# Running maxima stored to DRAM, and each tile's last rows gathered from there, in a two-layer graph network

## The edit

The scan's result, turned back to edges on partitions, is stored whole to `run_d` by SyncE, group by group. For each tile, GpSimd gathers the rows of `run_d` that its nodes end at, and TensorE transposes them. The index of a node's last edge is the number of destinations that are not above it, less one: GpSimd first gathers seven windows of 512 destinations (`tab_d`, float16), and VectorE counts in them, four nodes for each partition and window. Degrees are differences of these counts, so the degree products over `adj`, the picks and their copies go; a node's destination term is folded into `wc`.

```diff
 def turn(t):
-    return NG + 2 if t == NT - 1 else last_group(t)
+    return NG + 1 if t == NT - 1 else last_group(t)
...
 # SyncE
+                def store_run(g):
+                    sp.wait_ge(st_sb, g + 1)
+                    sp.dma_start(run_d[512 * g:512 * g + 512, :].rearrange("(p b) f -> p b f", b=4),
+                                 St[:, g % 2, :].rearrange("p (b f) -> p b f", f=F)).then_inc(run_st[g % 2], 16)
...
                 for k in range(NG + 5):
                     if 2 <= k < NG:
                         load_edges(k)
+                    if 2 <= k <= NG + 1:
+                        store_run(k - 2)
                     own_rows(k)
...
-                    for t in tiles(k, 9):
-                        store_scale(t)
+                    if k == 8:
+                        ends_out()
+                    if k == 9:
+                        ends_in()
+                    if k == 12:
+                        store_scale()
...
 # ScalarE
+            nc.scalar.activation(dst_t[:, :, :], dst_f[:, :, :], ACT.Identity, bias=low_c[:, 0:1]).then_inc(dst_f_ready, 1)
...
+            act.dma_start(tab_d[0:c3, 0:SB].rearrange("(c q) e -> q c e", q=P), dst_t[:, 0:BB - 1, :]).then_inc(tab_st, 16)
...
-                        nc.scalar.copy(aggT[:, bass.ds(at, W)], A_BANK[s % 2][:, 384:384 + W]).then_inc(ae_sb, 1)
...
 # GpSimd
+                def windows():
+                    pool.wait_ge(found_sb, 1)
+                    pool.wait_ge(tab_st, 16 * 5)
+                    for i in range(QB):
+                        pool.indirect_dma_start(window(i), None, tab_d[:, :],
+                                                bass.IndirectOffsetOnAxis(ap=first_i[:, i:i + 1], axis=0)).then_inc(l_agg[0], 16)
+
+                def ends_of(t):
+                    g = last_group(t)
+                    if t == 0:
+                        pool.wait_ge(index_sb, 2)
+                    if t >= 2:
+                        pool.wait_ge(turned, t - 1)
+                    for i in (g - 1, g):
+                        pool.wait_ge(run_st[i % 2], 16 * (i // 2 + 1))
+                    pool.indirect_dma_start(agg[0:size(t), t % 2, :], None, run_d[0:512 * (g + 1), :],
+                                            bass.IndirectOffsetOnAxis(ap=eidx[0:size(t), t:t + 1], axis=0)).then_inc(l_agg[t % 2], 16)
+
+                windows()
                 for g in range(RAW, NG):
                     gathers(g)
+                    for t in range(NT):
+                        if min(last_group(t) + LEAD, NG - 1) == g:
+                            ends_of(t)
...
 # VectorE
+            dve.wait_ge(nat_T, 6)
+            for i in range(QB):
+                last = nc.vector.tensor_scalar(junk_s[:, i, :], M1[:, 0:NS], node_n[:, i, 0:1], None, ALU.is_le, ALU.add, accum_out=first_n[:, i, :])
...
-                def pick(g):
...
-                    nc.vector.tensor_tensor(sel[:, g % 2, :, :, :], near, lasts, ALU.is_equal).then_inc(picked, 1)
+                def count(i):
+                    dve.wait_ge(l_agg[0], 16 * QB)
+                    for r in range(QN):
+                        last = nc.vector.tensor_scalar(junk_t[r % 2], window(i), node_m[:, i, r:r + 1], None, ALU.is_le, ALU.add,
+                                                       accum_out=count_n[:, i, r:r + 1])
...
-                    link(nc.vector.scalar_tensor_tensor(h, M0[:, 0:k], c0_c, hasB[:, 0:k], ALU.add, ALU.mult))
-                    link(nc.vector.tensor_tensor(h, h, M0[:, P:P + k], ALU.add))
-                    nc.vector.tensor_scalar(hid(t)[:, 0:k], h, b1_c, 0.0, ALU.add, ALU.max).then_inc(hid_sb, 1)
+                    nc.vector.tensor_scalar(hid(t)[:, 0:k], M0[:, 0:k], c0_c, 0.0, ALU.add, ALU.max).then_inc(hid_sb, 1)
...
 # TensorE
-                    pe.wait_ge(st_sb, g + 1)
-                    pe.wait_ge(picked, g + 1)
-                    for s in supers(g):
-                        o = A_BANK[s % 2]
-                        for u in range(2):
-                            b = s % 2 * 2 + u
-                            last = nc.tensor.matmul(o[:, 384:384 + WIDE * W].rearrange("p (n w) -> p n w", w=W), St[:, b * P:(b + 1) * P],
-                                                    sel[:, g % 2, u, s % 2, :].unsqueeze(1).broadcast_to([P, WIDE, W]),
-                                                    start=u == 0, stop=u == 1)
                         last.then_inc(ae_ps, 1)
...
-                    for h in range(NT):
-                        nc.tensor.matmul(M1[:, 0:k], ones_b[:, :], adj[:, h, c:c + k], start=h == 0, stop=h == NT - 1)
-                    nc.tensor.transpose(M1[:, P:P + k], x_rows(t)[0:k, :], ident[0:k, 0:k]).then_inc(deg_ps, 1)
+                    nc.tensor.transpose(M1[:, 0:k], agg[0:k, t % 2, :], ident[0:k, 0:k])
+                    nc.tensor.transpose(M1[:, P:P + k], x_rows(t)[0:k, :], ident[0:k, 0:k]).then_inc(turned, 1)
```

More of the change, by code:

```diff
@@ L47 @@
 CR = 8
-WIDE = 8
+QN = 4
+QB = -(-N // (QN * P))
+QW = 2 * SB
+MID = 2048
+LEAD = 6
+TILE = 2
+ROWS_PER = 125
 NODES = "a source node, which is below N"
@@ L131, in gnn_kernel @@
     run_d = dram("run_d", [EW, F])
+    tab_d = dram("tab_d", [NS, QW], mybir.dt.float16)
+    end_d = dram("end_d", [1, 1 + QN * QB * P])
     ctx = ExitStack()
@@ L166, in gnn_kernel @@
         ident = sb("ident", [P, P])
-        ones_b = sb("ones_b", [P, P], bf16)
-        one_r = sb("one_r", [1, 1])
         eps = sb("eps", [P, 1])
-        scale_c = sb("scale_c", [P, NT])
+        low_c = sb("low_c", [P, 1])
+        minus = sb("minus", [1, 1])
         large = sb("large", [P, 1], i32)
@@ L184, in gnn_kernel @@
         adj = adj_w[:, :].bitcast(bf16).rearrange("p (h n) -> p h n", n=AW)
-        (xin, xT, zs_s, dst_i, src_i, w_s, dst_f, src_f, hi_i, hi_f, lo_f, rel, key_f, ends_f, key3_f, key2_f, res,
-         wp_s, mask_s, io_i, num_i, num_f, dn_i, dn_f, bad, over, wd, wdT, ww_row, ww_res, ww_p, none_s) = carve(
+        (xin, xT, zs_s, dst_i, src_i, w_s, dst_f, src_f, hi_i, hi_f, lo_f, rel, key_f, ends_f, key2_f, res,
+         wp_s, mask_s, io_i, num_i, num_f, dn_i, dn_f, bad, over, wd, wdT, ww_row, ww_res, ww_p, none_s,
+         dst_t, after_b, junk_s, count_e, at_i) = carve(
             adj_w,
@@ L190, in gnn_kernel @@
             (i32, BB, SB), (i32, BB, SB), (f32, BB, SB), (f32, BB, SB), (f32, BB, SB), (i32, BB, SB), (f32, BB, SB),
-            (f32, BB, SB), (f32, BB, SB), (f32, BB, SB), (f32, BB, SB), (f32, BB, SB), (f32, BB, P), (f32, BB, SB),
+            (f32, BB, SB), (f32, BB, SB), (f32, BB, SB), (f32, BB, SB), (f32, BB, P), (f32, BB, SB),
             (bf16, 3, BB, SB), (bf16, BB, SB),
-            (i32, 512), (i32, BB), (f32, BB), (i32, BB), (f32, BB), (f32, 4, BB), (f32, 5), (f32, F), (f32, F),
-            (f32, F), (f32, F), (bf16, 3, F), (bf16, 2))
+            (i32, 512), (i32, BB), (f32, BB), (i32, BB), (f32, BB), (f32, 6, BB), (f32, 5), (f32, F), (f32, F),
+            (f32, F), (f32, F), (bf16, 3, F), (bf16, 2),
+            (f16, BB, SB), (f32, BB, P), (f32, QB, NS), (f32, BB), (i32, QB, QN))
         AREA = 15776
@@ L199, in gnn_kernel, with window @@
         area = sb("area", [P, AREA])
-        (aggT, xr, xTt, hasB, tmp, hT, pt, zr, scB, edge,
-         src_n, lo_n, key_n, key3_n, key2_n, gring, hot_l, hot_d, hot_x, S, St, mask, sel, i_key, i_hi, i_rel, quad, raw_w) = carve(
+        (aggT, xr, xaT, tmp, hT, pt, zr, eidx, i_hi, _, edge,
+         src_n, lo_n, key_n, key2_n, gring, hot_l, hot_d, hot_x, S, St, mask, i_key, quad, raw_w) = carve(
             area,
-            (f32, AW), (f32, F), (f32, P), (bf16, P), (f32, P), (f32, P), (bf16, 3, F), (f32, 2, P), (f32, P), (bf16, WR, 512),
-            (i32, 2, NS), (f32, 2, NS), (f32, 2, NS), (bf16, 2, 2 * NG), (bf16, NS + 1),
+            (f32, AW), (f32, F), (f32, 2, P), (f32, P), (f32, P), (bf16, 3, F), (f32, 2, P), (i32, NT), (bf16, NT + 1), (f32, 26),
+            (bf16, WR, 512),
+            (i32, 2, NS), (f32, 2, NS), (f32, 2, NS), (bf16, NS + 1),
             (f32, GR * 4, F),
             (bf16, HR, 2, P), (bf16, HR, 2, COLS), (bf16, HR, NT + 1),
-            (f32, 2, 512), (f32, 512), (bf16, MR, 512), (f32, 2, 2, 2, W),
-            (f16, COLS + 1), (bf16, NT + 1), (bf16, W + 1), (bf16, 4, 3 * F), (f32, 1024))
+            (f32, 2, 512), (f32, 2, 512), (bf16, MR, 512),
+            (f16, COLS + 1), (bf16, 4, 3 * F), (f32, 1024))
+        agg = aggT[:, MERGED:MERGED + 2 * F].rearrange("p (a f) -> p a f", f=F)
+        node_n, node_m, first_n, count_n = carve(hT, (f32, QB, QN), (f32, QB, QN), (f32, QB, 1), (f32, QB, QN))
+        first_i = tmp[:, 0:QB].bitcast(i32)
+        end_n, end_i, part_i, deg, prev = carve(pt.rearrange("p a f -> p (a f)").bitcast(f32), (f32, NT), (i32, NT), (i32, NT), (f32, NT), (f32, NT))
+        junk_t = [b.rearrange("p a b -> p (a b)").bitcast(f16) for b in (xaT, agg)]
+        def window(i):
```

(168 more changed lines are left out.)

29 lines of the change are left out of this document (11 added, 18 removed).

## What the kernel has to compute

```python
Wd, Ws, ww = (Wm[:H], Wm[H:2 * H], Wm[2 * H])
msgs = z[edge_dst] @ Wd + z[edge_src] @ Ws + edge_weight[:, None] * ww[None, :] + bm
agg = segment_max(msgs, edge_dst, num_segments=n)
agg = where(deg[:, None] > 0, agg, 0)
hidden = relu(z @ W1a + agg @ W1b + b1)
x = layernorm(x + hidden @ W2 + b2)
# then twice, with h = relu(...) between
mean = segment_sum(x[src], dst) / maximum(deg, 1.0)[:, None]
mean @ Wl.T + bl + x @ Wr.T
# and out = layernorm(x + second_result)
```

## Baseline

| | before |
|---|---|
| time, median of 3 | 1172.69 us |
| profiled execution: time, span | 1172.56 us, 1170.5 us |
| TensorE busy | 987.1 us (84%) |
| VectorE busy | 846.5 us (72%) |
| GpSimd busy | 776.7 us (66%) |
| ScalarE busy | 402.9 us (34%) |
| granted TensorE clock, mean | 0.913 |
| HBM read, written | 103.60 MB, 12.68 MB |
| chain that ended last | GpSimd 56%, issue 20%, TensorE 13%, DMA 5% |

### Profiler output for the unedited kernel

The page is one execution under the profiler, slowest core; times in us unless marked ns, Lnnn a source line. Parts: engine busy times, 40 slices in busy tenths (PEclk is TensorE's granted clock), DMA queues, the critical chain, the costliest instruction groups (busy, mean ns, idle before and its releaser), DMA issues.

```text
span 1170.5 us, 24851 instructions
## 1 busy us (share of the span) xinstructions
PE 987.1 (84%) x6677; PEld 757.6 (65%) x6677; DVE 846.5 (72%) x3070; ACT 402.9 (34%) x1248; POOL 776.7 (66%) x828
## 2 busy tenths in 40 slices
PE   5788787897878888779887798898798999989997
PEld 4466576675656666566666676666566667646776
DVE  5588777777776877678777788787787778735455
ACT  3333333332332333333323333233333333212664
POOL 4777777777777777777777777777777777100332
PEclk9799978879798899889898989897899999989999
DMA  7433333334333444334433334433344355335321
GB/s 186 111 89 88 92 89 91 89 97 102 89 90 101 97 102 94 89 91 113 96 103 92 90 104 116 101 96 86 97 131 116 87 114 129 111 106 168 88 61 41
DMA packets 118182, 118.04 MB, mean 101 GB/s; under 512 B 23464, under 2 KB 102660, under 8 KB 118036
## 3 DMA queue, kind: packets, MB, share of 16 engines
q1 hardware_dynamic: 91110, 64.18, 21.1%
q0 software_dynamic: 24864, 50.97, 18.3%
q10 hardware_dynamic: 2061, 1.20, 0.4%
HBM read 103.60 MB, written 12.68 MB: 99 GB/s over the span
## 4 chain that ended last, share of the span: by engine, by line
POOL 56%; issue 20%; PE 13%; DMA 5%; SPq 3%; DVE 2%; ACT 0%; ACTq 0%; DVEq 0%
POOL area L925 56%; PE bank L1722 6%; DMA area<-zs_d,area 2%; PE bank L1591 1%; PE bank L1545 1%; DMA area<-scale_d 1%; PE bank L1483 1%; PE bank L1534 1%; SPq L500 1%; SPq L497 1%; SPq L443 1%; DMA adj_w<-in_dst_dram 1%; DMA area<-in_x_dram 1%; DMA area<-wp_d 1%; DVE area L1215 1%
## 5 line engine op out<-in xcount | busy, mean ns | idle before, releaser
L925 POOL DMA_INDIRECT area<-zs_d,area x757 | 725.6, 958 | 231.0 <-issue 228.6
L1111 DVE TENSOR_TENSOR_SCAN area<-area,bank 128x512 f32<-128x512 bf16 x196 | 249.4, 1273 | 217.3 <-PE bank L1483 206.1
L782 ACT CAST adj_w<-bank 128x325 f32 x391 | 176.3, 451 | 633.1 <-PE bank L1545 576.3
L1545 PE MATMUL bank<-area 128*128 128x104 f32 x1564 | 253.4, 311 | 0.0
L1092 DVE TENSOR_SCALAR area<-area 128x325 bf16<-128x325 f16 x782 | 250.1, 320 | 0.0
L1483 PE MATMUL bank<-ident,area 128*128 128x128 f32 x762 | 136.5, 306 | 128.9 <-DMA area<-zs_d,area 128.7
L1545 PEld LDWEIGHTS bank<-area 128*128 128x128 f32 x1564 | 223.3, 220 | 11.3
L1091 DVE TENSOR_SCALAR area<-area 128x128 bf16<-128x128 f16 x782 | 212.4, 272 | 0.6
L1483 PEld LDWEIGHTS bank<-ident,area 128*128 128x128 f32 x762 | 86.7, 150 | 182.9 <-DMA area<-zs_d,area 166.6
L1534 PE MATMUL bank<-area 128*128 128x325 bf16 x782 | 165.5, 329 | 0.6 <-DVE area L1093 0.6
L1524 PE MATMUL bank<-ident,area 128*128 128x128 f32 x782 | 129.7, 293 | 0.0
(11 more groups left out here) (166 smaller groups left out, 953.1 us busy)
## 6 DMA issues: line engine op xcount, KB each, us to landing
area<-mask_d SPq DMA_DIRECT2D x195, 128.0 KB
area<-zs_d,area POOLq DMA_INDIRECT x757
area<-zs_d SPq DMA_DIRECT2D x640, 0.5 KB
area<-wp_d SPq DMA_DIRECT2D x585, 3.0 KB
area<-parts_d SPq DMA_DIRECT2D x20, 384.0 KB, 7.8
zr_d<-area SPq DMA_DIRECT2D x24, 128.0 KB
area<-zr_d SPq DMA_DIRECT2D x6, 512.0 KB, 3.9
area<-scale_d SPq DMA_DIRECT2D x11, 256.0 KB, 4.1
```

Source lines behind the costliest of these rows:

```text
L782: nc.scalar.copy(adj[:, :, bass.ds(at, W)], A_BANK[s % 2][:, 0:COLS].rearrange("p (h w) -> p h w", w=W))
L925: pool.indirect_dma_start(gring[:, g % GR * 4 + s % 2 * 2 + u, :], None, x if g < RAW else zs_d[0:N, :], bass.IndirectOffsetOnAxis(ap=src_ ...
L1111: nc.vector.tensor_tensor_scan(S[:, g % 2, 0:n], mask[:, g % MR, 0:n], T_BANK[g % 2][:, 0:n], S[:, (g + 1) % 2, 511:512] if g else 0.0, AL ...
L1545: last = nc.tensor.matmul(o[:, 384:384 + WIDE * W].rearrange("p (n w) -> p n w", w=W), St[:, b * P:(b + 1) * P], sel[:, g % 2, u, s % 2, : ...
```

## Forecast, written ahead of the run

The prediction took GpSimd's unbroken queue of indirect gathers to bound the kernel: 1172.7 + 40 (32 more gathers) + 3 (waiting before the windows) - 3 (shorter tail) = 1212.7 us, predicted as 1212 us, range 1200 to 1230.

## Measured

Change in run time: +15.7%.

The changed kernel takes 1357.85 us, the median of 9 runs (1349.72 to 1364.53), against 1173.83 us, the median of 10 runs of the kernel before. The ratio is 1.1575, with a 95% interval of 1.1546 to 1.1604. The forecast was 1212 us, slower by 38 us; the kernel became slower by 184.

A forecast was written before the change was run, and what follows sets the result against it.

The forecast's parts named there:

- GpSimd bounds the kernel, one gather each 1.25 us, and 32 more add 40 us: GpSimd's queue from 14.7 to 998.2 us: gathers run without a break, so 32 more at 1.25 us add 40 us.
- add 256 KB a group, which the transfers should bear: Stores of the running maxima: 256 KB more a group, borne by the transfers, with no time counted.
- Fewer products on TensorE bring nothing in the long stretch: Long stretch: removing 1564 pick products (253.4 us), their copies (67.2 us) and degree products counts for nothing.
- 3 us of waiting ahead of the windows: Before the seven window gathers: GpSimd waits for the key table's store and VectorE's counts, 3 us.
- A tail shorter by 3 us: Behind the last gather: fewer products and an early scale save 8 us, the last tile gives back 5; net 3 us.
- The strongest way to the other side: Tail about 18 us shorter, gather gaps 0.27 for 0.30 us (24 us): about 1171 us; faster by over 0.2%: 0.03.

## Afterwards

### Why the prediction was wrong

The main cause of the measured outcome is a wait in SyncE's queue. The store of the running maxima waits until ScalarE has copied them, and SyncE, which works in order, issues nothing meanwhile: neither the four single source rows that it fetches for most groups nor the weight rows and mask of a coming group, without which TensorE can't start it. Two groups then take 11.9 us in the mean, where GpSimd's gathers need 10.2. With the store moved to ScalarE and all else left, the kernel took 1229.2 us in place of 1357.9; with the four fetches put ahead of the store, 1248.9; and the kernel before, with that wait added and nothing stored, took 1330.3 in place of 1171.3.

- **GpSimd bounds the kernel, one gather each 1.25 us, and 32 more add 40 us.** Right as a term: the 30 of the 32 that stand ahead of the last row gather are 37.5 us, and with the store off SyncE's queue the last row gather came 46.5 us later than before, of which 9.7 is other idle time. Wrong as the whole bound: in the changed kernel GpSimd waits 164.1 us for TensorE, where it waited 2.4, and idles 133.6 us more in all.
- **The stores "add 256 KB a group, which the transfers should bear".** This is the step that failed: it put the stores at nothing. It asked what the stores' bytes cost, and never what the store waits for and what stands behind it in the same queue. The transfers did bear the bytes: with all of them left, and issued from ScalarE, GpSimd waited 11.9 us for TensorE. What cost the time was the wait. The trace of the kernel before held a warning: TensorE waited 18.2 us on weight loads even then, and SyncE's issues for a group with single-row fetches came round every 4.26 us, of some 4.9 that a group had.
- **Fewer products on TensorE bring nothing in the long stretch.** Right. It was busy 987 us before and 889 after, and the long stretch didn't get shorter for it: GpSimd's gathers or SyncE's loop set the pace.
- **3 us of waiting ahead of the windows.** It was none: the seven gathers followed the first twenty at 1.25 us.
- **A tail shorter by 3 us.** It grew by 12 (172.3 to 184.5 us from the last row gather to the end), and by nearly as much with the store on ScalarE (183.7). The last two tiles' gathers wait 8.6 and 6.0 us for the stores of the last maxima, a trip that I sized at 5 us. The scale load that was to go stayed on the chain at 4.05 us, and a load of 5.73 us stands where one of 6.78 stood.
- **The strongest way to the other side** was a tail shorter by 18 us and shorter gaps between gathers; the gap stayed at 0.30 us. Its 1171 us also leaves out the 3 us of waiting that the forecast counts. The sentence looked for relief only, and not for a new wait.

The sum as measured, against the kernel before, on the profiled spans (1352.8 and 1170.5 us): 133.6 idle time of GpSimd + 37.5 gathers + 12.2 tail = 183.3, for a difference of 182.3. With the store on ScalarE the same terms are 9.7 + 37.5 + 11.4 = 58.6, for 57.9: without the loop the change still loses, and the time, 1229 us, lies at the upper end of the predicted range.

SyncE's issue time alone is not the cause either. The stores add 196 x 0.37 = 72 us of it; the order with the fetches first keeps all of that on SyncE and loses only 19.7 us against the store on ScalarE, and the wait added to the kernel before issues nothing.

A lower clock without the wait did not do it: TensorE's mean granted clock fell from 0.913 to 0.763, but it was 0.800 with the store on ScalarE (1229 us) and 0.868 with the wait alone in the kernel before (1330 us), so it does not order the times. But it is part of the loop. In one round of the changed kernel, from 609.2 to 620.3 us, TensorE was granted 0.54 of full speed, near its 1.2 GHz level, for the group that opened after 4.26 us of idling, and 1.00 for the one that followed on other work; the same steps took 3.64 and 2.34 us. Of the 11.1 us of that round 1.3 are thus the clock, and without them it would have been 9.8, under GpSimd's 10.2 (an estimate from one round). The kernel before with the wait alone shows the same, 0.53 from 606.3 to 612.5 us. The wait brings the lower clock with it, and no run parts the two; how much of the loss each makes up stays open.

The Trainium skill's page "DMA: Bandwidth & Descriptors", section "Issuing engines are not separate DMA queues", says that starting transfers from several engines saves only the time that the sequencer takes to start one. The runs here differ: the stores' issue is 72 us of SyncE, and taking it off SyncE saved 128.6 us; putting it later on the same queue, with no issue time saved, brought 108.9. What counts in addition is the wait that a queue carries. The Trainium skill's page "Perfetto Trace Analysis", section "DMA Instruction — HWDGE (DVE, Sync)", has the sequencer wait for its semaphores before it starts a transfer and go on only then, with the wait outside the shown time. The trace agrees: the store shows 0.37 us at 609.84 us, and what it held up in the queue is seen only as the gap before it, from 608.13 us.

### What to carry to other kernels

Cost a new transfer in three parts: its bytes, its issue time, and what its wait keeps back in the queue that issues it. Follow the in-order queue one round: if what stands behind the wait feeds the engine that the wait ends on, the round has a length, and it must be compared with the pace that bounds the kernel. Stores that wait on late results go on a queue with no early loads behind them, here that of ScalarE, which made the data (1229 us in place of 1358). And count a new wait of TensorE twice: the steps right after it can run at the lower clock (0.54 of full speed here, after 4.26 us of idling).

### What the runs showed of the hardware

- A load of four numbers from on-chip memory into SyncE's registers takes 1.0 to 1.6 us (median 1.12 before, 1.43 after), as long as issuing the four transfers that use them (1.52 us). It was about half of the 2.95 us that the reordering takes out of the loop.
- Running maxima at 256 KB a group raised the mean traffic from 101 to 140 GB/s with the store on ScalarE, and a gather's median was 0.944 us, against 0.947 before, with an issue gap of 0.30 us in both.
- TensorE's granted clock, which has the levels 1.2 and 2.4 GHz, was 0.73 of full speed from 600 to 1025 us of the changed kernel, while it idled in each group for weight rows, and 0.88 from 1030 to 1165 us, once the own rows had ended. It was 0.54 from 616.6 to 620.3 us, after TensorE had idled for 4.26 us, and 1.00 from 609.9 to 612.3 us, when it had gone on without a gap. The transposes of gathered rows (128 columns) went from 306 to 368 ns in the mean over the kernel.
